# Kronecker experts: the up gathers as a TensorE loop over two fixed table slices, and the sums written with pairs innermost

### Which function is being tuned?

```python
def kmoe(x_flat, W_router, A, B, scale, bias, d_in1, d_in2, d_out1, d_out2, top_k):
    logits = x_flat @ W_router.T
    vals, idx = jax.lax.top_k(logits, top_k)
    probs = jax.nn.softmax(vals, axis=-1)
    xs = x_flat.reshape(-1, d_in1, d_in2)
    Ag = A[idx]
    Bg = B[idx]
    Y = jnp.einsum('nkoi,nij,nkpj->nkop', Ag, xs, Bg)
    out = jnp.einsum('nkop,nk->nop', Y, probs).reshape(-1, d_out1 * d_out2)
    return out * scale + bias
h = kmoe(x_flat, W_up, A_up, B_up, scale_up, bias_up, D1, D2, F1, F2, TOP_K)      # 32x32 -> 64x64
h = jax.nn.gelu(h, approximate=False)
y = kmoe(h, W_down, A_down, B_down, scale_down, bias_down, F1, F2, D1, D2, TOP_K) # 64x64 -> 32x32
```

### Which lines change?

The up gathers (phases 0 and 1) become a loop of four turns on TensorE. A turn fills banks 0 to 3, two pairs of banks, from two fixed places `slices[:, 0]` and `slices[:, 1]` (the memory of `logit_sb`), into which VectorE copies the table's slices of 128 partitions x 128 elements, two pairs ahead. The waits of the loop compare with a register's value. All gathers go round 4 banks (`ROOMS`) instead of 6 (`RING`); the waits on `kept_act` and `kept_dve` are shifted by 2, and the wait for `y_kept` moves from the gather of phase 0 to `up`. VectorE writes the biased sums straight into `ht`, pairs innermost, and GELU works in place on `ht`.

```diff
+        slices = logit_sb[:, :, :].rearrange("p q (f j) -> p q f j", j=W1)
...
+        def up_pair(c, phase, i):
+            return (c * 2 + phase) * JOBS // 2 + i // 2
...
-            def ring_free(g, phase):
-                if g >= RING:
-                    pe.wait_ge((kept_act, kept_dve)[g % 2], (g - RING) // 2 + 1)
+            pe.sem_inc(kept_act, 2)
+            pe.sem_inc(kept_dve, 2)
+
+            def ring_free(g):
+                pe.wait_ge((kept_act, kept_dve)[g % 2], (g - ROOMS) // 2 + 3)
 
             def gather_up(c, phase):
-                if c and phase == 0:
-                    pe.wait_ge(y_kept, c * GROUPS // 4)
-                if c and phase == 1:
-                    pe.wait_ge(a_up_landed, 16 * c)
                 pe.wait_ge(ohu_ready, 2 * c + 1 + phase)
-                for i in range(0, JOBS, 2):
-                    g = gather_number(c, phase, i)
-                    ring_free(g, phase)
-                    ring_free(g + 1, phase)
-                    if g == RING - 2:
-                        pe.wait_ge(ohu_ready, 2)
-                    for f in range(PER_BANK):
-                        for r2 in range(2):
-                            for k in range(K2):
-                                for u in range(2):
-                                    half, to = slice(u * E, (u + 1) * E), (r2 * K2 + k) * W1
-                                    mm = pe.matmul(ring[to:to + W1, (g + u) % RING, f * P:(f + 1) * P],
-                                                   up_tables[phase][half, i // 2 * PER_BANK + f, :],
-                                                   ohu[half, phase, r2, k, :], start=True, stop=True)
-                                    if f == PER_BANK - 1 and r2 and k:
-                                        mm.then_inc(gathered, 1)
+                first = gather_number(c, phase, 0) // 2
+                with pe.Fori(0, JOBS // ROOMS) as j:
+                    for q in range(2):
+                        pe.wait_ge(slices_ready, j * 2 + (up_pair(c, phase, 0) + q + 1))
+                        pe.wait_ge(kept_act, j * 2 + (first + q + 1))
+                        pe.wait_ge(kept_dve, j * 2 + (first + q + 1))
+                        pe.sem_inc(pe_passed, 1)
+                        for f in range(PER_BANK):
+                            for r2 in range(2):
+                                for k in range(K2):
+                                    for u in range(2):
+                                        half, to = slice(u * E, (u + 1) * E), (r2 * K2 + k) * W1
+                                        mm = pe.matmul(ring[to:to + W1, 2 * q + u, f * P:(f + 1) * P],
+                                                       slices[half, q, f, :], ohu[half, phase, r2, k, :],
+                                                       start=True, stop=True)
+                                        if f == PER_BANK - 1 and r2 and k:
+                                            mm.then_inc(gathered, 1)
...
             def up(c):
                 pe.wait_ge(xb_made, PARTS * K2 * (c + 1))
-                pe.wait_ge(kept_act, (c * GATHERS + 2 * JOBS) // 2)
-                pe.wait_ge(kept_dve, (c * GATHERS + 2 * JOBS) // 2)
+                pe.wait_ge(kept_act, (c * GATHERS + 2 * JOBS) // 2 + 2)
+                pe.wait_ge(kept_dve, (c * GATHERS + 2 * JOBS) // 2 + 2)
+                if c:
+                    pe.wait_ge(y_kept, c * GROUPS // 4)
...
-                    act.activation(ht[:, :, g * G:(g + 1) * G].rearrange("p f n -> p n f"), h[:, g * G:(g + 1) * G, :],
-                                   ACT.Gelu).then_inc(h_ready, 1)
+                    act.activation(ht[:, :, g * G:(g + 1) * G], ht[:, :, g * G:(g + 1) * G], ACT.Gelu).then_inc(h_ready, 1)
...
+            def take_slices(c, phase, i):
+                if i >= JOBS:
+                    phase, i = phase + 1, i - JOBS
+                if phase == 2:
+                    return
+                if c and phase and i < 2:
+                    dve.wait_ge(a_up_landed, 16 * c)
+                dve.tensor_copy(slices[:, i // 2 % 2, :, :],
+                                up_tables[phase][:, i // 2 * PER_BANK:(i // 2 + 1) * PER_BANK, :]).then_inc(slices_ready, 1)
+
             def gather(c, phase):
+                if phase == 0:
+                    take_slices(c, 0, 1)
+                    take_slices(c, 0, 3)
...
                     dve.tensor_copy(dst, src).then_inc(kept_dve, 1)
+                    if phase < 2:
+                        take_slices(c, phase, i + 3)
...
-                    dve.scalar_tensor_tensor(h[:, g * G:(g + 1) * G, :],
-                                             ring[:, second_bank(g), :].rearrange("p (n f) -> p n f", n=G),
-                                             scale_u[:, 0:1], bias_u[:, :].unsqueeze(1).to_broadcast([P, G, W2]),
+                    dve.scalar_tensor_tensor(ht[:, :, g * G:(g + 1) * G],
+                                             ring[:, second_bank(g), :].rearrange("p (n f) -> p f n", n=G),
+                                             scale_u[:, 0:1], bias_u[:, :].unsqueeze(2).to_broadcast([P, W2, G]),
                                              ALU.mult, ALU.add).then_inc(biased, 1)
```

More of the change, by code:

```diff
@@ L2013, in kronecker_experts @@
         up_kept, up_turned = m.sem("up_kept_k"), m.sem("up_turned_k")
+        slices_ready, pe_passed = m.sem("slices_ready_k"), m.sem("pe_passed_k")
         gap_ready, gate_ready = m.sem("gap_ready_k"), m.sem("gate_ready_k")
@@ L2251, in gather_down @@
                     g = gather_number(c, phase, i)
-                    ring_free(g, phase)
-                    ring_free(g + 1, phase)
+                    ring_free(g)
+                    ring_free(g + 1)
                     for f in range(2):
@@ L2257, in gather_down @@
                                 half = slice(u * W2, (u + 1) * W2)
-                                mm = pe.matmul(ring[r2 * W2:(r2 + 1) * W2, (g + u) % RING, f * K2 * P:(f + 1) * K2 * P],
+                                mm = pe.matmul(ring[r2 * W2:(r2 + 1) * W2, (g + u) % ROOMS, f * K2 * P:(f + 1) * K2 * P],
                                                down_tables[phase - 2][half, i + f, :],
@@ L2265, in down @@
             def down(c):
-                pe.wait_ge(kept_act, (c * GATHERS + 4 * JOBS) // 2)
-                pe.wait_ge(kept_dve, (c * GATHERS + 4 * JOBS) // 2)
+                pe.wait_ge(kept_act, (c * GATHERS + 4 * JOBS) // 2 + 2)
+                pe.wait_ge(kept_dve, (c * GATHERS + 4 * JOBS) // 2 + 2)
                 pe.wait_ge(blanked, 1)
@@ L2337, in gather_into @@
                 return ((g1, g2)[phase][:, :, i * PER_BANK:(i + 1) * PER_BANK],
-                        ring[:, g % RING, :].rearrange("p (f n) -> p n f", n=P))
+                        ring[:, g % ROOMS, :].rearrange("p (f n) -> p n f", n=P))
             first = i % 2 * JOBS + i // 2 * 2
             return ((g3, g2)[phase - 2][:, :, :].rearrange("p n (k s) -> p k n s", k=K2)[:, :, :, first:first + 2],
-                    ring[:, g % RING, :].rearrange("p (s k n) -> p k n s", k=K2, n=P))
+                    ring[:, g % ROOMS, :].rearrange("p (s k n) -> p k n s", k=K2, n=P))
         @block.scalar
```

### What did one profiled run look like?

One profiled execution on the slowest core, in us unless ns is written; L12 is line 12 of the kernel. 1 busy time (PEld: TensorE's weight loads), 2 busy tenths in 40 slices (PEclk: granted clock), 3 DMA queues, 4 the chain that ended last, 5 costly groups with the idle time before them and its releaser, 6 DMA issues. The chain is left out here.

```text
span 2539.5 us, 55345 instructions
## 1 busy us (share of the span) xinstructions
PE 2229.5 (88%) x23606; PEld 1299.9 (51%) x23606; DVE 1781.6 (70%) x2985; ACT 1354.5 (53%) x2262; POOL 334.6 (13%) x191
## 2 busy tenths in 40 slices
PE   7999999999999898899999999879988676767665
PEld 4522222222222375467777777766644465555554
DVE  1888888888886174699889999944778455554535
ACT  4477777777777664455545555532223252524342
POOL 4300000000000013000000000002023542333320
PEclk9999999999999998999999999989999888988888
DMA  6462242332400111000000000010013212111110
GB/s 183 131 89 28 26 51 26 40 37 27 51 1 1 33 50 34 0 1 1 1 1 1 1 1 1 1 39 1 1 64 131 63 28 62 28 46 28 44 38 19
DMA packets 83739, 89.33 MB, mean 35 GB/s; under 512 B 18947, under 2 KB 67750, under 8 KB 82342
## 3 DMA queue, kind: packets, MB, share of 16 engines
q1 hardware_dynamic: 83494, 85.79, 15.7%
HBM read 60.19 MB, written 25.17 MB: 34 GB/s over the span
## 5 line engine op out<-in xcount | busy, mean ns | idle before, releaser
L420 DVE TENSOR_REDUCE top<-scores 128x1 f32<-128x1024 f32 x512 | 602.5, 1218 | 106.7 <-PE scores L256 106.7
L403 ACT ACTIVATE XT<-front 128x512 f32<-128x512 f32 x1024 | 552.6, 600 | 152.0 <-PE front L267 139.4
L267 PE MATMUL front<-qs,ks 99*128 99x512 bf16 x1024 | 347.1, 383 | 8.7 <-ACT XT L403 4.6
L256 PE MATMUL scores<-ks,qs 96*128 96x512 bf16 x1024 | 341.1, 380 | 6.0 <-DVE top L420 5.9
L267 PEld LDWEIGHTS front<-qs,ks 99*128 99x128 bf16 x1024 | 97.5, 97 | 324.5 <-ACT XT L403 238.1
L1090 DVE SCALAR_TENSOR_TENSOR both<-both,picks,expd 128x1024 f32<-128x1024 f32 x128 | 162.3, 1279 | 0.0
L1010 ACT ACTIVATE act_t<-pw_e 128x1024 f32<-128x1024 f32 x32 | 32.8, 1026 | 234.5 <-PE pw_e L920 234.5
L256 PEld LDWEIGHTS scores<-ks,qs 96*128 96x128 bf16 x1024 | 99.8, 98 | 101.3 <-DVE top L420 15.0
L1083 DVE TENSOR_TENSOR both<-sim 128x1024 f32<-128x1024 f32 x128 | 150.6, 1219 | 0.0
L981 ACT ACTIVATE expd<-both,shift 128x1024 f32<-128x1024 f32 x128 | 138.1, 1139 | 4.3 <-DVE both L1083 3.8
L898 PE MATMUL pg<-XT,spare 128*128 128x512 f32 x256 | 123.1, 604 | 8.8 <-DVE early L1029 8.8
(11 more groups left out here) (334 smaller groups left out, 3772.8 us busy)
## 6 DMA issues: line engine op xcount, KB each, us to landing
qs<-q_parts SPq DMA_DIRECT2D x96, 128.0 KB, 6.8
ks<-k_parts SPq DMA_DIRECT2D x96, 128.0 KB, 7.3
hot_d<-kept_xt SPq DMA_DIRECT2D x112, 64.0 KB, 2.1
q_parts<-spare SPq DMA_DIRECT2D x16, 384.0 KB, 3.1
k_parts<-spare SPq DMA_DIRECT2D x16, 384.0 KB, 2.9
X<-in_x SPq DMA_DIRECT2D x8, 512.0 KB, 8.6
kept_x<-Z SPq DMA_DIRECT2D x4, 1024.0 KB, 3.8
kept_xt<-XT SPq DMA_DIRECT2D x8, 512.0 KB, 3.5
```

The source lines that it names most:

```text
L256: mm = pe.matmul(scores[:, slot, half * CH:(half + 1) * CH], qs[0:STACK, u % SLOTS, h, q * P:(q + 1) * P], ks[0:STACK, u % SLOTS, h, half ...
L267: pe.matmul(scores_t[:, n % BANKS, :], ks[0:ROWS, u % SLOTS, h, kb * P:(kb + 1) * P], qs[0:ROWS, u % SLOTS, h, qh * CH:(qh + 1) * CH], sta ...
L403: act.activation(probs[:, t % DEPTH, h, :], scores_t[:, n % BANKS, :], ACT.Exp, scale=float(HD) ** -0.5).then_inc(probs_ready, 1)
L420: dve.tensor_reduce(top[:, n % TOPS:n % TOPS + 1], scores[:, slot, :], AX.X, ALU.max).then_inc(job_read, 1)
```

### How long did it take before?

| | us |
|---|---|
| median of three runs (2529.6 to 2536.58) | 2530.9 |
| the profiled execution's own time | 2541.24 |
| its span in the trace | 2539.5 |
| TensorE matmul busy, all of the span | 2229.5 (88%) |
| VectorE busy | 1781.6 (70%) |
| ScalarE busy | 1354.5 (53%) |
| GpSimd busy | 334.6 (13%) |
| instruction queue of q8: 187 packets | 3.06 MB |

### What was predicted before the run?

The prediction took TensorE in the up gathers to be bound by straight-line code arriving too slowly. From 2531 us it took 30 for eight gathers and 6.5 for GELU, giving about 2495 us, range 2472 to 2550.

### Did it help?

The kernel now needs 0.68% less time.

| | before | after |
|---|---|---|
| median of seven runs, us | 2529.6 (2524.98 to 2536.58) | 2513.55 (2507.8 to 2516.96) |
| ratio of the runs, 95% interval | | 0.9932 [0.9915, 0.9948] |
| the profiled execution's own time / its span, us | 2541.24 / 2539.5 | 2509.62 / 2507.8 |

By the ratio the kernel became 17 us faster (0.0068 x 2529.6; interval 13 to 21.5). The two traces differ by more, 31.7 us, because the profiled execution of before lies above all seven timed runs: single traces tell where time went, the ratio tells how much.

What follows compares the result with a forecast made beforehand.

Steps and rivals of the forecast that it cites:

- TensorE was short of code: In the up gathers: 127 matmuls in 2.07 us, then 1.7 us waiting for straight-line code; about 15.2 us per gather.
- 1.2 was forecast: In the gather loop: with two pairs of banks circulating, one pair costs about 1.2 us, eight 9.6.
- The opposing case: Gather loop's body brought in again each jump back: 7.5 us a turn in place of 3.8, 2645 us; slower 0.21.
- at most 0.33: In the gather loop: the new slice copy takes at most 0.33 us, by the nearest 128x128 row.
- 30 us over eight gathers: Up gathers: each falls from 15.2 to 11.5 us, 3.7 less, making 30 us over eight.
- Its own terms: Per gather: eight pairs at about 1.2 us make 9.6, with one code gap 11.5 us.
- all on the path: Up gathers: the whole 30 us saved over eight gathers counts in the kernel's time.
- 1.04 us throughout: In the gather loop: TensorE takes 1.04 us for a pair of banks.
- GELU's share: GELU without strided writes, from 1.11 us towards ScalarE's 0.59 for as many elements: together 6.5 us less.
- 14 GELUs in a row: One chunk's chain ends in 14 GELUs, 12.8 us: some 5 us go there, about 0.5 at each other tail.
- cost little: Gathers' banks: four rooms in place of six cost little of the 30 us gain.

### Why was the prediction only half right?

The forecast was 2495 us, 36 us less; the time went down, and lay inside the range, but the fall was 17 us.

**Right: TensorE was short of code, and a loop's code stays in place.** The forecast read the gaps without a cause, 127 matmuls in 2.07 us and then 1.7 us of nothing, as straight-line code arriving too slowly. The loop is four turns of two pairs of banks, 128 matmuls each, in each of eight gathers. The instruction queue moved 24 packets less, one for each repeated turn, and the gathers' waits without a cause fell from 35.5 to 6.2 us; with the loop written out the packets came back and the kernel took 2547.5 us, 0.55% above before. An undisturbed pair of banks cost 1.25 us, where 1.2 was forecast. The opposing case, code brought in again at each jump, did not occur.

**The step that failed: the slice copy at "at most 0.33" us inside 1.2 us a pair, worth 30 us over eight gathers.** The loop alone, without the new GELU, brought 12 us in the timed runs, and part of that lies in `up`, the stage that multiplies with what was gathered. A slice is the piece of the table that a pair of banks needs, copied by VectorE. The rows are worked in four chunks, and in the traces the stretches from the end of `down`, a chunk's last stage, to the next `up` (in chunk 0 from the turning of the one-hot rows) sum to 150.2 us before and 140.4 after, 10 us less, and to 123.8 with the slices on ScalarE, 26 less. VectorE's copy of a slice from SBUF to SBUF takes 0.21 us with GpSimd idle and up to 1.97 us while GpSimd multiplies tokens into `xb`. TensorE waits for it, and a turn of two pairs then takes 3.9 us, as long as the code-starved gather took for as many matmuls. Ten turns of 32 are hit, by up to 1.4 us each. This is the main cause of the shortfall. With the slices copied by ScalarE the kernel took 2501.1 us, ratio 0.9876 [0.9851, 0.9901], 31 us under before; less the 6.3 us of GELU that leaves the loop, its effect on `up` included, some 25 of the forecast 30. With GpSimd's instruction cut short in chunks 1 to 3, and over before the gather, every slice copy there fell to 0.22 us. Of what ScalarE gained over the whole change, 16.6 us by these stretches and 14 in the timed runs, some 5.8 are that the first slices no longer stand in VectorE's queue behind other work; the other 8 to 11 are the held copies. Those 5.8 us are a second wait that the forecast did not count. (Its own terms give 11.3 us for a gather, not 11.5; over eight that is under 2 us.)

The sign stood in the trace of before. A line that builds one-hot rows, also a 128x128 instruction of VectorE on SBUF, took 0.34 us in the median and 1.92 at the longest, and that one ran beside GpSimd's same instruction (timeline of before: start, us, engine, line, count, idle before):

```profile
1974.65 7.72 POOL L2098 TENSOR_SCALAR xb<-hot_d,own_k 128x1024 f32<-128x1024 f32 x2 [3.74 <-DMA hot_d<-kept_xt]
...
1978.66 1.92 DVE L2453 TENSOR_SCALAR hot_u<-iota_s,idx_u,gate_u 128x128 f32<-128x128 f32 x1
```

The forecast called the mean of a neighbouring line, 0.329 us, "at most", and did not ask what else runs during the gather of B up. The Trainium skill, page "SBUF — State Buffer", section "SBUF: two separate sides", says that VectorE's single-source copies in their two-port mode and GpSimd's instructions exclude each other, while ScalarE has ports of its own. The traces agree: 0.30 us on ScalarE beside the same GpSimd work.

**Mis-sized, smaller: the gather around `finish`, and the clock.** In chunks 1 to 3 the second gather of a chunk (A up) is cut in two by a wait for `finish`, VectorE's last work on the chunk before. The forecast had every gather all on the path and took a pair of banks at 1.04 us throughout. But the matmuls ahead of that wait run beside `finish` and gain nothing: 192 of the gather's 512 in before, and with four rooms and two slices 128 in after, where the three waits grew from 13.5 to 17.6 us. What follows the waits shrank by 4.5 us in all (33.7 to 29.2), where the forecast has some 11. After the wait TensorE's granted clock is down, as windows of after with this line's instructions show (us, PE busy, PEld busy, PEclk, DMA share, GB/s):

```profile
2130.70:2137.40 6.70, 6.64 (x256) 6.14 (x256) 0.56 0.71 165
2137.70:2139.90 2.20, 2.17 (x128) 1.78 (x128) 1.00 1.04 257
```

At 0.56, near the 1.2 GHz level, 256 matmuls took 6.64 us; at 1.00, 2.4 GHz, 128 took 2.17. That is 2.3 us lost in this gather. Before had the same low clock there, 0.64, but it was partly hidden by the gaps for code.

**Missed in the other direction: the stage behind the loop.** The forecast gave `up` nothing but GELU's share. In the traces the loop alone shortened `up` over four chunks from 139.7 to 129.5 us. 4.8 of these 10 us are fewer waits without a cause (50.0 to 45.2): its first gap for code comes some 124 matmuls later in every chunk, as in chunk 0 after 218 in place of 94. Another 4.9 are shorter matmul time, at a mean granted clock of 0.95 in place of 0.91. The size is uncertain: with loop and new GELU three traces have 122.3 to 127.1 us, with the new GELU and no loop two have 131.2 and 134.2. That the later gap comes from code arriving during the loop is read from the traces; no run isolates it.

**GELU: the total came out, its parts did not.** Forecast 6.5 us; alone it brought 6.3 us, ratio 0.9975 [0.9963, 0.9988], which is 3 to 9 us. One GELU fell from 1109 to 630 ns. But the forecast had 5 us in the one chunk where 14 GELUs in a row ended the chain. They ran beside TensorE's matmuls, so only the tail counts: TensorE's wait for GELU there fell from 3.7 to 2.5 us, and over all four chunks from 12.1 to 8.8. That the sum agrees is in part luck.

**Open: four rooms "cost little".** In the loop an undisturbed turn took 2.5 us with four rooms, near the forecast 2.4. Written out, slices and four rooms cost 20 us more than GELU alone without them (ratios 1.0055 and 0.9975), but that run holds both, and its slice copies are held by GpSimd too. What the rooms cost by themselves no run shows.

### What carries over to other kernels?

Here gaps with no releaser every 127 matmuls, with an instruction queue that moves a packet per 256 instructions, meant that TensorE waits for code; a loop whose body is about one packet removed them, and the straight-line stage behind it became shorter too. Whatever the loop then needs every turn becomes the new pace: before giving a small copy to VectorE, look at what GpSimd does at that time and at the longest, not the mean, duration of like instructions. If GpSimd is at work on SBUF there, give the copy to ScalarE, and watch where it stands in its engine's queue. A long chain on one engine is worth only what another engine waits for it at its end.

### What did the runs show of the hardware?

GpSimd holds VectorE's copy in two parts of its instruction, and not between them. The instructions of GpSimd that multiply tokens into `xb` last some 3.8 us each. In the trace of the whole change ten slice copies that began 0.16 to 0.68 us into one of them all ended 2.11 to 2.15 us into it, and ten that began 2.63 to 2.67 us into one took 0.21 us. One copy that began 3.03 us into it was held again and ended 0.09 us after it, as the next rows show (GpSimd, then VectorE). One that began 0.11 us into it was not held.

```profile
1985.31 3.89 POOL L2103 TENSOR_SCALAR xb<-ohd,own_k 128x1024 f32<-128x1024 f32 x1
...
1988.34 0.95 DVE L2469 COPY logit_sb<-up_table 128x128 f32<-128x128 f32 x1
```

With the loop written out a copy that began 2.73 us into the instruction was held to its end as well (1.10 us). The page "SBUF — State Buffer" of the Trainium skill, in the same section, has the lock last for the whole instruction; these traces show a break in it from about 2.1 to 2.7 us, with the reserve that spans on GpSimd are rough. VectorE's copies out of PSUM into SBUF ran beside the same instructions at their usual 0.69 us.
